# A deformable-convolution and linear-attention kernel: a PSUM bank for each half of the convolution, and layer 1 with its norms and exponentials moved by chunks

## Chip, core and metric

One of the cores of a Trainium2 chip runs the kernel. The metric is the device time of one execution in microseconds; the time before is the median of three runs.

## The reference

The input `x` is 8 images of 256 channels, 64 by 64. Layer 0 adds a modulated deformable 3x3 convolution of the group-normalised image; layer 1 adds a linear attention over the 4096 pixels with a root-mean-square norm before and after it.

```python
# layer 0: xn = gn(x)
out = conv3x3(xn, w_off) + b_off                  # 27 channels: dy, dx, mask of 9 taps
sampled = bilinear(xn, ys + dy, xs + dx)          # 9 taps of every pixel
x = x + einsum('bkhw,ok->bohw', sampled * sigmoid(mask), w_conv)
# layer 1
xn = rms_norm(gn(x), g1)
q, k, v = split(einsum('oc,bchw->bohw', w_qkv, xn), 3)      # 4 heads of 32
k, v = concat([mem_k, k]), concat([mem_v, v])
q = softmax(q, over the 32) * 32 ** -0.5 ; k = softmax(k, over the pixels)
context = einsum('bhdn,bhen->bhde', k, v)
x = x + rms_norm(einsum('oc,bchw->bohw', w_out, einsum('bhde,bhdn->bhen', context, q)) + b_out, g2)
```

## The kernel before

The kernel is written by hand for each engine, with semaphores between them. `x` holds one image in SBUF, 128 partitions by 2 halves of channels. An image goes through two stages.

**The loop of layer 0** (`macros`, on each engine) has 16 macros of 12 steps; step `g` is `12 * m + j`. In a step TensorE samples one strip of the image with 6 matmuls (`sample`, L1422) into one of three banks (2, 3, 4); ScalarE copies it to fp16 (`sampled_high`, L1088), VectorE takes the remainder (`sampled_low`, L773). Beside that, the coefficients of the next macro's taps are made (`coefficients`: TensorE L1354 and L1362, ScalarE L1067 and L1074, VectorE L750 and L758), and TensorE convolves the samples of the macro before: `conv` (L1377) has 108 matmuls of 256 columns, 54 for each half of the output channels, spread over the steps of the macro by the table `cut` (0 in step 0, then 10 in most steps). Both halves are accumulated in one bank, `BANK_O` = 5. VectorE adds them to `x` and takes statistics of the sum in `add_conv` (L780, L785) behind step 11; `conv` of the next macro waits in its step 1 for that (`x1_ready`), and for the last remainder (`s_lo`). The convolution of macro 15 stands behind the loop.

**The preparation of the next image** runs inside the loop (`front` by the plan `INLINE`), for the first image ahead of it (`front_alone`, plan `ALONE`). It takes 8 chunks of 512 pixels, a new one each 16 steps (7 in `ALONE`), each through steps `k` of 0 to 14: normalise (VectorE L653), fp16 high part (ScalarE L1030), low part (VectorE L663, `k` 2 and 3), transposes to DRAM scratch (TensorE L1298, `k` 4 and 6, copies L1044 and L669), the offset convolution (L1313, `k` 5 and 6), its high and low part (ScalarE L1047 `k` 7, VectorE L729 `k` 8), `spread_out` (L1328, `k` 9) into two banks, and its readers in `k` 10 to 14 (ScalarE: Tanh L1053, Abs L1055, Relu L1059; VectorE L679 to L705). Bank 6 takes the transposes and one half of the spread, bank 7 the offset convolution and the other. In the first 13 steps the output of the image before is finished as well (`output_step`, `output_unit`), in banks 5, 6 and 7.

**Layer 1** (`layer1`) begins when the last statistics are there. Group norm (small operations), then for all 8 chunks: squares on ScalarE (L1185), the sum of two halves on VectorE (L915), column sums by one-column matmuls on TensorE (L1511); then one square root and one reciprocal for all. Only then come the chunks of `w_qkv` (L1537, four tiles each), copied out with the inverse norm as scale (L1205, L1207), with the softmax of the queries inside each chunk: maxima, subtraction and maxima of the keys on VectorE (L944, L946, L948), Exp on ScalarE (L1212), sum, reciprocal and product on VectorE (L950, L952, L954), transposes back (L1526) and a copy (L1194). Behind the last chunk the maxima of the keys are reduced and spread (L957 to L968), then for each chunk VectorE shifts the keys (L976), ScalarE takes their Exp (L1221) and TensorE adds to the context (L1554). L1568 closes that sum, and four small steps lead to `m2` (L994), which the output needs.

The order of all of it is the order of the code on each engine.

## Time and profile before

| | us |
|---|---|
| median of 3 runs (4311.83 to 4314.62) | 4313.57 |
| the profiled execution | 4316.23 |
| its span in the trace | 4314.4 |
| TensorE matmuls busy | 3839.8 (89%) |
| TensorE weight loads busy | 3194.2 (74%) |
| VectorE busy | 3026.4 (70%) |
| ScalarE busy | 2348.6 (54%) |
| mean granted clock of TensorE | 0.944 |

One image of the middle, the second, runs through its loop from 697.1 to 1093.5, through the convolution of its last macro to 1107.6, through layer 1 to 1205.2, and the loop of the next begins at 1218.7; an image takes 521.5 us. In the rows, PE is TensorE's matmuls and PEld its weight loads, DVE is VectorE, ACT is ScalarE. In brackets behind a row of the timeline stands how long the engine had been idle before it, and what ended that.

### The profile page before, as it was taken

What the parts mean: (1) busy time and instruction counts of PE and PEld (TensorE: products, weight loads), DVE (VectorE), ACT (ScalarE), POOL (GpSimd) and SP (SyncE); (2) the same over time, 40 slices, a digit from 0 to 9 for tenths busy, and PEclk for the clock granted to TensorE, in tenths of its full rate; (3) what the DMA queues carried; (4) which work ended last, traced back from release to release, by engine and by line L of the source; (5) the groups of instructions that cost most, each with busy time, mean ns of one, the idle gap of its engine ahead of it and who ended that gap; (6) DMA issues with size and microseconds to landing.
All of it is one profiled execution on the core that took longest, in us unless ns stands there. A gap on an engine that the chain in (4) does not pass through costs nothing.

```text
span 4314.4 us, 86665 instructions
## 1 busy us (share of the span) xinstructions
PE 3839.8 (89%) x35313; PEld 3194.2 (74%) x35313; DVE 3026.4 (70%) x6193; ACT 2348.6 (54%) x4929; POOL 11.8 (0%) x21
## 2 busy tenths in 40 slices
PE   2699988999889998999889998899988999889987
PEld 1388767877678776877768777687776877679975
DVE  5777757777567775777658775677757777567646
ACT  0455546555565554655456554655546555465545
POOL 0000000000000000000000000000000000000000
PEclk7799989999899998999979999899989999899988
DMA  4343212433034320433204331053311433023211
GB/s 126 126 137 96 89 32 88 137 103 99 16 115 125 110 86 7 145 116 106 76 5 160 108 108 61 32 161 109 98 42 62 148 103 103 28 76 95 91 40 40
DMA packets 318655, 388.69 MB, mean 90 GB/s; under 512 B 20398, under 2 KB 251310, under 8 KB 317966
## 3 DMA queue, kind: packets, MB, share of 16 engines
q1 hardware_dynamic: 318250, 383.07, 27.9%
q8 instruction: 281, 4.60, 0.4%
q14 instruction: 124, 1.02, 0.1%
HBM read 314.11 MB, written 68.88 MB: 89 GB/s over the span
## 4 chain that ended last, share of the span: by engine, by line
PE 60%; DVE 22%; ACT 11%; issue 5%; DMA 1%; SPq 0%; DVEq 0%; ACTq 0%; POOL 0%
PE bank L1377 21%; PE bank L1422 11%; PE bank L1537 8%; PE bank L1313 5%; DVE work L773 4%; DVE work L750 3%; ACT work L1088 2%; PE bank L1400 2%; PE bank L1554 2%; PE bank L1354 2%; PE bank L1511 2%; PE bank L1390 2%; PE bank L1298 2%; DVE x L780 2%; PE bank L1362 2%
## 5 line engine op out<-in xcount | busy, mean ns | idle before, releaser
L1377 PE MATMUL bank<-work,wt 128*128 128x256 f16 x13824 | 1725.6, 272 | 59.9 <-DVE x L780 59.7
L1377 PEld LDWEIGHTS bank<-work,wt 128*128 128x128 f16 x13824 | 1325.0, 97 | 203.4 <-issue 63.1
L773 DVE TENSOR_TENSOR work<-bank,work 128x360 f16<-128x360 f32 (+1 forms) x1536 | 846.9, 551 | 387.9 <-ACT work L1088 376.5
L1088 ACT ACTIVATE work<-bank 128x360 f16<-128x360 f32 (+1 forms) x1536 | 747.3, 487 | 473.7 <-PE bank L1422 448.5
L1422 PE MATMUL bank<-work 128*128 128x180 f16 (+1 forms) x9216 | 1001.6, 246 | 1.9 <-issue 0.9
L1422 PEld LDWEIGHTS bank<-work 128*128 128x128 f16 x9216 | 775.7, 97 | 54.7 <-issue 33.9
L1074 ACT ACTIVATE work<-work 128x512 f16<-128x512 f32 (+1 forms) x640 | 375.4, 586 | 502.6 <-DVE work L750 502.6
L750 DVE SCALAR_TENSOR_TENSOR work<-work,bank 128x512 f32<-128x512 f32 (+1 forms) x640 | 401.2, 627 | 228.6 <-ACT work L1067 204.6
L1067 ACT ACTIVATE work<-bank,small 128x512 f32<-128x512 f32 (+1 forms) x640 | 409.9, 640 | 276.9 <-PE bank L1354 264.2
L758 DVE SCALAR_TENSOR_TENSOR work<-work 128x512 f16<-128x512 f32 (+1 forms) x640 | 404.9, 633 | 53.2 <-ACT work L1074 49.6
L1537 PE MATMUL bank<-wqkvt,work 128*128 128x384 f32 x1024 | 360.6, 509 | 3.0 <-ACT c L1189 3.0
L1537 PEld LDWEIGHTS bank<-wqkvt,work 128*128 128x128 f32 x1024 | 199.8, 200 | 136.0 <-issue 21.4
L1362 PE MATMUL bank<-vhat,pick_y 128*128 128x128 f16 x2304 | 235.3, 220 | 9.0 <-DVE work L750 7.7
L1313 PE MATMUL bank<-work,wofft 128*32 128x504 f16 (+1 forms) x3456 | 243.2, 398 | 0.0
L1354 PE MATMUL bank<-dxw,pick_x 128*128 128x256 f16 x1152 | 232.6, 275 | 4.9 <-ACT work L1067 4.9
L1362 PEld LDWEIGHTS bank<-vhat,pick_y 128*128 128x128 f16 x2304 | 176.7, 98 | 38.8 <-DVE work L750 21.4
L1400 PEld LDWEIGHTS bank<-work 128*128 128x128 f32 x1024 | 134.4, 201 | 94.1 <-issue 72.5
L1400 PE MATMUL bank<-work 128*128 128x128 f32 x1024 | 150.2, 292 | 56.5 <-DVE x L813 42.6
L780 DVE SCALAR_TENSOR_TENSOR x<-bank,wall,x 128x256 f32<-128x256 f32 x256 | 111.1, 475 | 91.7 <-PE bank L1377 90.8
L1313 PEld LDWEIGHTS bank<-work,wofft 128*32 128x32 f16 x3456 | 91.9, 100 | 106.3 <-issue 27.7
L1511 PE MATMUL bank<-ones,work 128*128 128x1 f32 x512 | 114.4, 353 | 61.9 <-DVE work L915 61.9
L1511 PEld LDWEIGHTS bank<-ones,work 128*128 128x128 f32 x512 | 111.6, 328 | 64.7 <-DVE work L915 64.7
(162 smaller groups left out, 3449.3 us busy)
## 6 DMA issues: line engine op xcount, KB each, us to landing
work<-xt_scratch SPq DMA_DIRECT2D x1536, 128.0 KB
work<-in_x_dram SPq DMA_DIRECT2D x64, 512.0 KB, 4.3
xt_scratch<-work SPq DMA_DIRECT2D x128, 256.0 KB, 3.4
x<-in_x_dram SPq DMA_DIRECT2D x64, 512.0 KB, 5.7
out_dram<-x SPq DMA_DIRECT2D x64, 512.0 KB, 3.0
work<-in_x_dram SPq DMA_DIRECT2D x48, 640.0 KB, 4.2
work<-in_x_dram SPq DMA_DIRECT2D x16, 576.0 KB, 6.0
x<-in_L_conv_w_conv_dram SPq DMA_DIRECT2D x1, 2304.0 KB, 10.2
```

Of the source, the lines that this page charges most:

```text
L750: nc.vector.scalar_tensor_tensor(a_full[:, 0:n], t_abs[:, 0:n], 1.0, bank[BANK_HY][:, 0:n], ALU.subtract, ALU.mult).then_inc(s("a_full"), 1)
L758: nc.vector.scalar_tensor_tensor(lo, a_full[:, 0:n], 0.0, hi, ALU.max, ALU.subtract).then_inc(s("a_lo"), 1)
L773: nc.vector.tensor_tensor(lo, src, hi, ALU.subtract).then_inc(s("s_lo"), 1)
L1067: nc.scalar.activation(t_abs[:, 0:n], bank[BANK_HX][:, 0:n], ACT.Abs, bias=small[:, 0:1], scale=1.0 / SX).then_inc(s("hx_read"), 1)
L1074: nc.scalar.activation(hi, a_full[:, 0:MP * len(TAPS[f])], ACT.Relu).then_inc(s("a_hi"), 1)
L1088: nc.scalar.activation(hi, src, ACT.Copy).then_inc(s("s_hi"), 1)
L1313: ins = mm(dst[:, :, a0:a1], wofft[:, e, a, :], src[:, :, a0 + dx:a1 + dx], start=e < 4 and (a, b) == (0, 0), stop=e + 4 >= KK * NH and (a ...
L1362: ins = mm(dst[:, :, y, :], pick_y[:, k, y, :], src[:, :, y, :], start=True, stop=True, skip_group_check=True)
L1377: ins = mm(bank[BANK_O][:, oh * MP:(oh + 1) * MP].rearrange("p (u n) -> p u n", u=MB), wt[:, k * NH + half, a, oh * P:(oh + 1) * P], S[par ...
L1400: ins = mm(bank[BANK_T][:, h * UP + t * P:h * UP + (t + 1) * P], ow[m % 3][:, t * C + h * P:t * C + (h + 1) * P], odiag[m % 2][:, t * P:(t ...
L1422: ins = mm(dst, xt[:, u, t, a * C + h * P:a * C + (h + 1) * P], src, start=h == 0 and (a, b) == (0, 0), stop=(a, b) == PASSES[-1], skip_gr ...
L1537: ins = mm(bank[t][:, 0:3 * HID], an[n % 2][:, h, t * P:(t + 1) * P], wqkvt[:, h, :], start=h == 0, stop=h == NH - 1)
```

## The change

The first part is in layer 0. The halves of `conv` accumulate in a bank each (5 and 7), and each is added by itself: half 0 behind step 7 of the same macro, half 1 behind step 1 of the next one. The inline preparation gives bank 7 up and does all in bank 6, one use behind the other; its chunks have 24 steps and follow each other by 15, so that the last nine of one stand beside the first nine of the next. The two halves of `spread_out` stand in steps `k` 15 and 19, with Abs and Relu behind the first and Tanh (`k` 20) behind the second. The transposes of the next chunk (`k` 5, the same step `g`) wait for that Tanh. The plan `ALONE` uses banks 6, 7, 2 and 3 and keeps its spacing.

The second part is in layer 1. A first part runs over the chunks with squares two chunks ahead of the copies and sums, root and reciprocal one ahead, and ends each chunk with the maxima and the subtraction; a second part does Exp of the queries, their sums and products, the transposes, and beside them the keys and the context.

```diff
+INLINE = Plan(17, 5, 58, 15, 5, 6, 7, 8, (10, 11), 12, 13, 15, 16, 19, 20, 23, (6, 6, 6, 6))
+ALONE = Plan(0, 1, 14, 7, 4, 5, 6, 7, (5, 6), 7, 8, 9, 10, 9, 11, 14, (6, 7, 2, 3))
-    BANK_HX, BANK_HY, BANK_S, BANK_O = 0, 1, (2, 3, 4), 5
+    BANK_HX, BANK_HY, BANK_S, BANK_O = 0, 1, (2, 3, 4), (5, 7)
...
# VectorE, layer 0
+        def add_conv(i, m, h):
+            done, added = ("conv_half", "conv_done")[h], ("x1_half", "x1_ready")[h]
+            dve.wait_ge(s(done), i * NM + m + 1 + 2)
+            v = x[:, h, ds(m * MP, MP)]
+            nc.vector.scalar_tensor_tensor(v, bank[BANK_O[h]][:, 0:MP], wall[:, 0, 3:4], v, ALU.mult,
+                                           ALU.add).then_inc(s(added), 1)
+            dve.wait_ge(s(added), i * NM + m + 1 + OPEN)
+            nc.vector.bn_stats(st[1][:, h, ds(m, 1), :], v).then_inc(s(f"st1_ready{h}"), 1)
...
-                if m >= 1 and j == NJ - 1:
+                if m >= 1 and j == 7:
-                    add_conv(i, m - 1)
-            add_conv(i, NM - 1)
+                    add_conv(i, m - 1, 0)
+                if m >= 2 and j == 1:
+                    add_conv(i, m - 2, 1)
+            add_conv(i, NM - 2, 1)
+            for h in range(NH):
+                add_conv(i, NM - 1, h)
...
# TensorE, layer 0
+                if c == 0:
+                    pe.wait_ge(s("x1_half"), G + OPEN)
+                if c == CONV_HALF:
+                    pe.wait_ge(s("x1_ready"), G + OPEN)
...
         def transposes(n, c, t, plan):
             if t == 0:
                 pe.wait_ge(s("xn_lo"), (n * NC + c + 1) * NH)
-                pe.wait_ge(s("r_act"), n * NC + c + OPEN)
-                pe.wait_ge(s("r_read"), n * NC + c + OPEN)
+                pe.wait_ge(s("xt_copied1"), n * NC + c)
+                if plan is INLINE:
+                    pe.wait_ge(s("r_tanh"), n * NC + c + OPEN)
...
# VectorE, layer 1
+            for n in range(NC):
+                if n + 1 < NC:
+                    normalized(n + 1)
+                if n + 2 < NC:
+                    summed(n + 2)
+                if n + 1 < NC:
+                    inverse_norm(n + 1)
+                maxima(n)
...
+            for n in range(NC):
...
+                nc.vector.tensor_tensor(ekx[u].rearrange("p (t d) -> p t d", t=4), kv[:, 4 * n:4 * n + 4, 0:HID],
...
+                if n + 2 < NC:
+                    softened(n + 2)
...
# ScalarE, layer 1
+            squares(0)
+            squares(1)
+            root(0)
+            for n in range(NC):
+                if n + 2 < NC:
+                    squares(n + 2)
+                act.wait_ge(s("rnorm"), i * NC + n + 1)
+                for t in range(4):
...
+                    if t == 1 and n + 1 < NC:
+                        root(n + 1)
...
# TensorE, layer 1
+            sums(0)
             for n in range(NC):
                 pe.wait_ge(s("an_ready"), i * NC + n + 1)
                 for t in range(4):
...
+                    if t == 0 and n + 1 < NC:
+                        sums(n + 1)
```

`softened(n)` is the sum, reciprocal and product of the queries' softmax, `maxima(n)` the three operations L944, L946 and L948.

How the order moves, at three places. VectorE, image 0, the end of a macro in the loop; before, both halves stand behind the sample of step 11 (bank 4), ahead of the next macro's first coefficients:

```order
L773 TENSOR_TENSOR work<-bank3,work 128x2x18x10
L641 BN_STATS stats0<-work 128x6 x2
L773 TENSOR_TENSOR work<-bank4,work 128x2x18x12
L780 SCALAR_TENSOR_TENSOR x<-bank5,wall,x 128x256 x2
L785 BN_STATS stats1<-x 128x6 x2
L750 SCALAR_TENSOR_TENSOR work<-work,bank1 128x512
L773 TENSOR_TENSOR work<-bank2,work 128x2x18x12
```

After, half 0 stands alone behind the sample of step 7, and nothing stands behind that of step 11 (the last row but one):

```order
L776 TENSOR_TENSOR work<-bank3,work 128x2x18x10
L784 SCALAR_TENSOR_TENSOR x<-bank5,wall,x 128x256
L787 BN_STATS stats1<-x 128x6
L753 SCALAR_TENSOR_TENSOR work<-work,bank1 128x256
L776 TENSOR_TENSOR work<-bank4,work 128x2x18x10
L761 SCALAR_TENSOR_TENSOR work<-work 128x256
L776 TENSOR_TENSOR work<-bank2,work 128x2x18x10
L776 TENSOR_TENSOR work<-bank3,work 128x2x18x10
L641 BN_STATS stats0<-work 128x6 x2
L776 TENSOR_TENSOR work<-bank4,work 128x2x18x12
L753 SCALAR_TENSOR_TENSOR work<-work,bank1 128x512
```

TensorE, image 0, steps 77 and 78 of the loop after the change, where one chunk of the preparation hands bank 6 to the next: L1389 is the second half of the spread, L1349 the transposes of the next chunk, L1447 the convolution (4 matmuls of half 0 in bank 5, 6 of half 1 in bank 7), L1494 the samples:

```order
L1494 MATMUL bank4<-work 128x216 x6
L1447 MATMUL bank5<-work,wt 128x256 x10
L1389 MATMUL bank6<-work,spread16 128x512 x2
L1418 MATMUL bank0<-dxw,pick_x 128x256 x2
L1426 MATMUL bank1<-vhat,pick_y 128x2x64 x4
L1494 MATMUL bank2<-work 128x216 x6
L1447 MATMUL bank5<-work,wt 128x256 x4
L1447 MATMUL bank7<-work,wt 128x256 x6
L1349 MATMUL bank6<-ident16,work 128x128 x8
L1494 MATMUL bank3<-work 128x180 x6
```

Before, the two halves of the spread stood together, and no transposes followed for ten steps. ScalarE, layer 1 of image 0, the first chunks after the change, where L1225 are the squares, L1232 a root, L1244 and L1246 the copies of a tile (before, all 16 squares stood ahead of one root and all copies):

```order
L1216 ACTIVATE gst<-gst 128x2
L1225 ACTIVATE work<-x,gst 128x512 x4
L1232 ACTIVATE c<-bank 128x4
L1225 ACTIVATE work<-x,gst 128x512 x2
L1244 ACTIVATE work<-bank,c 128x128
L1246 ACTIVATE work<-bank,c 128x256
L1244 ACTIVATE work<-bank,c 128x128
L1246 ACTIVATE work<-bank,c 128x256
L1232 ACTIVATE c<-bank 128x4
L1244 ACTIVATE work<-bank,c 128x128
```

The Exp of the queries (with its table load) now follows behind the last of these copies.

## Rows read from the trace of the kernel before

**Rows 1.** Windows (us, busy of each engine, granted clock): the loop of image 1
```profile
697.00:1093.50 396.50, 375.34 (x3942) 322.02 (x3940) 308.73 (x632) 233.41 (x482) 0.00 (x0) 1.00 0.37 118
```

**Rows 2.** Waits of TensorE in that loop: us in total, times, longest
```profile
PE bank L1377 <- DVE x L780: 7.2, 9, 2.2
PE bank L1298 <- DVE work L663: 5.4, 8, 1.0
PE bank L1328 <- DVE work L729: 3.9, 3, 1.3
```

**Rows 3.** Timeline (start, us): samples, ScalarE and convolution at steps 108 and 123
```profile
916.09 1.18 PE L1422 MATMUL bank<-work 128*128 128x216 f16 x12
916.85 0.53 ACT L1088 ACTIVATE work<-bank 128x432 f16<-128x432 f32 x1
...
949.24 1.25 PE L1377 MATMUL bank<-work,wt 128*128 128x256 f16 x10
951.39 0.45 ACT L1088 ACTIVATE work<-bank 128x360 f16<-128x360 f32 x1
```

**Rows 4.** Groups of instructions: Tanh of the preparation and its table load
```profile
L1053 ACT ACTIVATE work<-bank,bias_r 63x512 f32<-63x512 f32 x64 | 43.0, 672 | 6.7 <-PE bank L1328 6.6
L1053 ACT ACT_TABLE_LOAD x8 | 10.3, 1283 | 0.1
```

**Rows 5.** Timeline: VectorE at the end of the loop and behind the last convolution
```profile
1094.09 0.61 DVE L773 TENSOR_TENSOR work<-bank,work 128x432 f16<-128x432 f32 x1 [1.07 <-ACT work L1088]
1094.61 0.86 DVE L780 SCALAR_TENSOR_TENSOR x<-bank,wall,x 128x256 f32<-128x256 f32 x2
...
1107.61 0.88 DVE L780 SCALAR_TENSOR_TENSOR x<-bank,wall,x 128x256 f32<-128x256 f32 x2 [11.35 <-PE bank L1377]
1108.52 0.75 DVE L785 BATCH_NORM_STATS2 stats<-x 128x6 f32<-128x256 f32 x2
```

**Rows 6.** Timeline: squares of one chunk
```profile
1119.28 1.52 ACT L1185 ACTIVATE work<-x,gst 128x512 f32<-128x512 f32 x2 [1.28 <-PE bank L1511]
```

**Rows 7.** Windows of L1511 alone: the stage of the sums
```profile
1117.30:1133.60 16.30, 14.29 (x64) 13.95 (x64) 0.50 0.00 1
```

**Rows 8.** Timeline: chunks of the projection, and the last one
```profile
1134.35 6.01 PE L1537 MATMUL bank<-wqkvt,work 128*128 128x384 f32 x11 [0.38 <-ACT c L1189]
...
1152.82 0.60 PE L1526 MATMUL bank<-ident,work 128*128 128x128 f32 x4
...
1175.65 5.33 PE L1537 MATMUL bank<-wqkvt,work 128*128 128x384 f32 x16
```

**Rows 9.** Windows: six chunks of the projection, the second to the seventh
```profile
1141.80:1175.60 33.80, 33.80 (x121) 20.55 (x120) 27.15 (x48) 23.81 (x61) 0.00 (x0) 1.00 0.00 1
```

**Rows 10.** Windows of L1554 alone: the context matmuls at either clock
```profile
1190.90:1196.80 5.90, 5.83 (x27) 5.86 (x28) 0.50 0.00 0
1196.90:1201.50 4.60, 4.59 (x39) 4.25 (x37) 1.00 0.01 4
```

**Rows 11.** Timeline: VectorE and TensorE behind the last projection chunk
```profile
1181.78 0.69 DVE L944 TENSOR_REDUCE c<-work 128x16 f32<-128x512 f32 x1 [1.79 <-ACT work L1207]
...
1183.89 0.69 DVE L950 TENSOR_REDUCE c<-work 128x16 f32<-128x512 f32 x1
...
1185.50 1.03 DVE L957 TENSOR_REDUCE work<-work 128x128 f32<-128x512 f32 x1
...
1187.09 0.29 DVE L959 TENSOR_REDUCE c<-bank 128x1 f32<-128x128 f32 x1 [0.56 <-PE bank L1545]
...
1189.03 0.29 DVE L968 COPY work<-bank 128x128 f32<-128x128 f32 x1 [0.89 <-PE bank L1547]
...
1189.47 2.68 DVE L976 TENSOR_TENSOR work<-work 128x512 f32<-128x512 f32 x4
...
1199.65 0.63 ACT L1221 ACTIVATE work<-work 128x512 f32<-128x512 f32 x1 [0.42 <-PE bank L1554]
...
1201.42 0.48 PE L1568 MATMUL bank<-memv,work 4*128 4x129 f32 x2
```

More of the change, by code:

```diff
@@ L300, in chunk_steps @@
     def chunk_steps(plan, g):
-        return [(c, g - plan.at - plan.space * c) for c in range(NC) if 0 <= g - plan.at - plan.space * c <= LAST_STEP]
+        return [(c, g - plan.at - plan.space * c) for c in range(NC) if 0 <= g - plan.at - plan.space * c <= plan.last]
     def front_end(plan):
-        return plan.at + plan.space * (NC - 1) + LAST_STEP
+        return plan.at + plan.space * (NC - 1) + plan.last
     def statistics_at(plan, g):
@@ L886, in far_macro @@
                     far_low((far * NM + m) * NO + o, o)
-                add_conv(i, m)
+                for h in range(NH):
+                    add_conv(i, m, h)
             for c in range(NC):
@@ L895, in layer1 @@
         def layer1(i):
-            dve.wait_ge(s("st1_ready"), (i + 1) * NM)
+            for h in range(NH):
+                dve.wait_ge(s(f"st1_ready{h}"), (i + 1) * NM)
             for t in range(2):
@@ new lines, in layer1, with softened @@
+            normalized(0)
+            for n in range(2):
+                summed(n)
+            inverse_norm(0)
+            for n in range(NC):
[6 more added lines that the diff above has]
+                maxima(n)
+            def softened(n):
+                u, at = n % 2, i * NC + n
+                sm, rs = c2[:, 3 * u + 1, :], c2[:, 3 * u + 2, :]
+                qd.at(i * (4 * NC) + 2 * NC + 2 * n)
@@ L1188, in layer1, with squares @@
-            act.wait_ge(s("norm_sums"), i + 1)
-            nc.scalar.activation(c1[:, 0, :], bank[2][:, 0:NB], ACT.Sqrt).then_inc(s("norm_sqrt"), 1)
-            act.wait_ge(s("rnorm"), i + 1)
-            def q_back(n):
+            def squares(n):
+                u = n % 2
+                act.wait_ge(s(f"sq_used{u}"), i * (NC // 2) + n // 2 + OPEN)
+                for h in range(NH):
+                    ins = nc.scalar.activation(sq[u][:, h, :], x[:, h, n * CH:(n + 1) * CH], ACT.Square,
+                                               bias=gst[1][:, 10, h:h + 1], scale=gst[1][:, 9, h:h + 1])
+                ins.then_inc(s(f"sq_ready{u}"), 1)
@@ new lines, in q_exponential @@
+            def q_exponential(n):
+                act.wait_ge(s("q_shifted"), i * NC + n + 1)
+                v = q_soft[:, n * CH:(n + 1) * CH]
+                nc.scalar.activation(v, v, ACT.Exp).then_inc(s("q_exp"), 1)
+            for n in range(3):
+                q_exponential(n)
+            act.wait_ge(s("kdiag_ready"), i + 1)
+            nc.scalar.activation(ekm[:, 0:MEM], memk[:, :], ACT.Exp, bias=c2[:, 6, 3:4]).then_inc(s("ekm_ready"), 1)
+            for n in range(NC):
+                u = n % 2
+                act.wait_ge(s("k_shifted"), i * NC + n + 1)
+                act.wait_ge(s(f"ctx_done{u}"), i * (NC // 2) + n // 2 + OPEN)
+                nc.scalar.activation(ek[u], ekx[u], ACT.Exp).then_inc(s(f"ek_ready{u}"), 1)
+                if n + 3 < NC:
+                    q_exponential(n + 3)
@@ L1317, in offsets, with spread_out @@
                 ins.then_inc(s("off_ready"), 1)
-        def spread_out(n, c):
+        def spread_out(n, c, e, plan):
             pe.wait_ge(s("off_copied"), n * NC + c + 1)
-            pe.wait_ge(s("xt_copied1"), n * NC + c + 1)
             if isinstance(n, int):
                 pe.wait_ge(s("off_low"), n * NC + c + 1)
-            for e, b in enumerate((BANK_F0, BANK_F1)):
-                if isinstance(n, int):
-                    for part in range(2):
-                        ins = mm(bank[b][:, :], spread16[:, e, :], off_hl[part], start=part == 0, stop=part == 1)
-                else:
-                    ins = mm(bank[b][:, :], spread[:, e, :], offs[:, c * CH:(c + 1) * CH], start=True, stop=True)
-            ins.then_inc(s("r_ready"), 1)
+            if e == 0 and plan is ALONE:
+                pe.wait_ge(s("r_act"), n * NC + c + OPEN)
+                pe.wait_ge(s("r_read"), n * NC + c + OPEN)
+            if e == 1 and plan is INLINE:
+                pe.wait_ge(s("r_act"), n * NC + c + 1 + OPEN)
+                pe.wait_ge(s("r_read"), n * NC + c + 1 + OPEN)
+            if e == 1 and plan is ALONE:
+                pe.wait_ge(s("r_tanh"), n * NC + c + OPEN)
+            dst = bank[plan.banks[2 + e]]
+            if isinstance(n, int):
+                for part in range(2):
+                    ins = mm(dst[:, :], spread16[:, e, :], off_hl[part], start=part == 0, stop=part == 1)
+            else:
+                ins = mm(dst[:, :], spread[:, e, :], offs[:, c * CH:(c + 1) * CH], start=True, stop=True)
+            ins.then_inc(s(("r_ready", "m_ready")[e]), 1)
         def front(n, g, plan):
```

322 lines of the change are left out of this document (147 added, 175 removed).

## The prediction

> **What bounds the kernel now.** I read the share of each engine first, then windows over the stages of one image, then in each stage what TensorE waits for, and last the timeline where a stage ends. An image takes 521.5 us: 396.5 in the loop, 14 in the last convolution, 97.6 in layer 1, 13.5 until the next loop. In the loop TensorE's matmuls are busy 375.3 of 396.5 us at the full granted clock (1.00), VectorE 308.7, ScalarE 233.4 [rows 1]. So TensorE bounds it, and the most that any edit of waits can give there is the 21.2 us in which it idles. Of these, three waits hold 16.5 us [rows 2]: the convolution behind the addition of the one before (7.2), the transposes behind the low part (5.4), the spread behind the low part of the offsets (3.9). The reader is to see that each is a wait of at most 2.2 us for VectorE, and that they come a few times in 192 steps.
>
> In layer 1 one engine after the other sets the pace. From 1117.3 TensorE does 64 one-column matmuls in 16.3 us at a granted clock of 0.50 [rows 7]; nothing of the projection has begun, though its inputs need the group norm alone. Then the projection runs from 1134.35 to 1181.0 [rows 8], TensorE without a gap (33.8 of 33.8 us), VectorE 27.2, ScalarE 23.8 [rows 9]. Behind it comes a chain that is mostly VectorE's, until the last context matmul at 1201.4 [rows 11].
>
> **The sum.** It is made against the profiled execution's own 4316.2 us, which lies 2.7 above the median of 4313.6.
>
> *The convolution's halves.* No instruction is added: two additions and two statistics of a macro stand apart, 108 matmuls go to two banks. In the loop the 7.2 us of waiting for the addition go: half 0 is added behind step 7 and used again in step 1 of the next macro, half 1 behind step 1 and used in step 6. What stays in step 1 is the wait for the last remainder, which VectorE now makes without 1.6 us of addition and statistics behind it. At the end of the loop the last convolution started when the addition ended, at 1095.47; the remainder that it also needs was there at 1094.70 [rows 5]: 0.8 us. Behind it only one addition and one statistics are left of two each, 0.88 and 0.75 us [rows 5]: 0.8 us. That makes 1.6 us for each of 8 images: **-12.6**.
>
> *The preparation.* Its instructions are the same, and the loop has room for them: it ends in step 186 as before. Its chunks now leave two steps between low part and transposes and two between the low part of the offsets and the spread, where it was one, and a step is 2.07 us; the 5.4 and 3.9 us go. With the addition that makes 16.5 us in each of the 7 loops that have a preparation (in the eighth the convolution did not wait but at its end). What comes in their place is new: at seven places of a loop TensorE's transposes wait for the Tanh that ScalarE does in the same step, behind the copy of that step's sample. Behind the transposes in TensorE's queue stand the next step's coefficients and samples, and so everybody. The trace has no such wait, but shows where the two engines stand. In step 108 the sample ends at 916.8 and no convolution follows in a step 0; ScalarE is through with its copy at 917.4 [rows 3], Tanh is 0.67 [rows 4]: 1.3 us of waiting. In step 123 the convolution ends at 950.5 and ScalarE's copy at 951.8 [rows 3]: 2.1. The kindest case is a step with 10 matmuls of convolution (1.25 us) and a copy that starts with the end of the sample, some 0.2. Once in a loop the table load of 1.28 us [rows 4] is in it too. So the price is between 7 x 0.2 + 1.3 = 2.7 and 7 x 2.1 + 1.3 = 16 us a loop. I take 7 x 1.5 with the load in it, 10.5, nearer to the two rows than to the kind case, since VectorE's crowded steps (`k` 15 to 18, where the next chunk's normalisation and low parts fall beside the readers of the spread) now come two steps ahead of the handoff, and ScalarE's copies wait on coefficients from VectorE. Net 6.0 us a loop, for 7 loops: **-42** (ends -97 and -4).
>
> The preparation of the first image keeps its spacing and its chain; I give it nothing.
>
> *Layer 1, first part.* Before, from 1117.3 to 1181.0: 63.7 us. A projection chunk takes 5.63 us (six in 33.8) [rows 9], of which four transposes are 0.5 [rows 8], so 5.1. The 46.6 us of eight chunks are 8 x 5.1, 7 x 0.5 and 2.3 that the low clock costs at the start. After, the transposes are gone from it and the column sums are in it: at the low clock eight matmuls take 1.8 us [rows 7], at the full one as many with 129 columns take 0.94 (39 in 4.59 us; 27 took 5.83 at 0.50) [rows 10]. So 1.8 + 8 x 5.1 + 7 x 0.94 + 2.3 = 51.5 us: 12.2 less. The other engines are covered: a chunk is now 6.0 us long, and ScalarE's work in it goes from 4.0 us [rows 9] by 1.5 of squares [rows 6] less 1.2 of Exp and copy to 4.3, VectorE's from 4.5 by some 1.0 of sums and small steps less 1.6 of softmax [rows 11] to 3.9. Were that cover gone, a chunk would cost its excess over 6.0. For 8 images: **-98**.
>
> *Layer 1, second part.* Before, from the end of the projection (1181.0) to the last context step (1201.4): 20.4 us. After, counted from the end of the projection, VectorE's rows in the new order [rows 11]: 0.8 until the last tile is copied, 2.1 for the last maxima (1181.78 to 1183.89), 1.0 for the reduction of the keys' maxima, 1.6 for the first softmax product (1183.89 to 1185.50), 1.5 for the four small steps and the copy without their waits for TensorE, which the products cover, 1.6 for the second product, then eight shifts of 0.67 and six products of 1.6 between them, 15.1; 0.7 for the last Exp, 1.4 for eight context matmuls between either clock [rows 10]: 25.8 us, 5.4 more. The Exp table load lies beside maxima and reduction. Bounds: 5.0 with the last context at the full clock; if the clock stays low, TensorE paces it with 8 x 1.75 and 6 x 1.1 (four transposes at about twice the 0.6 of rows 8, an estimate) from 9.4 us on, 30.4 in all, 10.0 more. I take the first, for the full clock came back in the contexts before as well. For 8 images: **+43** (ends +40 and +80).
>
> Sum: -12.6 - 42 - 98 + 43 = -109. So the profiled execution would be 4207 and the median **4204 us**.
>
> **A rule weighed.** From 1190.9 to 1196.8 the granted clock was 0.50, the level of 1.2 GHz, after TensorE had had little to do since 1181, and it came back to 1.00 under the contexts [rows 10]. The Trainium skill (TensorE: Matmul & The Clock Gate, HAM oscillation) says that bursts with waits between them are each begun at the low clock and pay for the change every time. It speaks against the second part: by it the sum would have the +80 for the +43.
>
> **Rivals.** *The handoff eats the loop's gain.* The wait for Tanh costs 2.1 us each as in step 123: -4 for -42, **4242**. For it: ScalarE lagged that much behind a crowd of VectorE, and crowds now come before each handoff. Against: five of seven handoffs are in steps with a convolution, and the lag in step 108 was 0.6.
>
> *The second part at the low clock.* The rule above as a mechanism of this kernel: contexts and transposes come each 2.3 us with gaps between, and TensorE stays at 1.2 GHz: **4241**. For it the quiet before it; against it that a context and four transposes fill 1.5 of 2.3 us even at the full clock.
>
> *More than forecast.* TensorE's weight loads are busy 322.0 of 396.5 us in the loop [rows 1]. The Trainium skill (Perfetto Trace Analysis, Identifying the Most-Contended Engine) holds this the better measure of how near TensorE is to its limit, which would leave more than the 21 us of gaps. In rows: all handoffs at 0.2 us give -97 for -42, **4149**.
>
> *Slower: the first part at the low clock.* The column sums kept TensorE busy 14.3 of 16.3 us and the granted clock stayed 0.50 [rows 7]; it rose only under the projection. Now such sums stand in every chunk. If they keep it down, the 51.5 us become some 95 (a matmul at 0.50 took 0.216 us where it took 0.118 at 1.00 [rows 10]), +350 over 8 images: **4554**. It decides from about 27 us more of low clock an image, which cost the 13.7 us that an image gains. Against it: the sums are under a sixth of a chunk, and transposes in that place left the clock at 1.00 for 33.8 us [rows 9].
>
> That the change does not do what it says is excluded by the order of the instructions.
>
> **How the numbers follow.** The forecast, both parts paying, has 0.60, the handoff 0.17, the low clock in the second part 0.10, the larger gain 0.08, the slower rival 0.05. The range takes the first four with the bounds of the handoff and of the second part, not both at their worst: 4150 to 4275. A difference of 0.2%, 9 us, is about what a measurement of this kernel can tell. Faster by more than that: 0.93, leaving some for a sum of small new waits; same 0.02; slower 0.05.
>
> **What would show it.** The waits of the convolution's first matmul, of the transposes behind the low part and of the spread are gone from TensorE's waits in a loop, and the transposes wait for Tanh instead, 7 times, 8 to 13 us. A loop takes 390 us. The projection ends 51 to 52 us after the first column sum, its chunks 6.0 us apart, the granted clock at 1.00 from its first chunk on. The last context step comes 25 to 27 us behind it, with VectorE nearly without a gap. Layer 1 is 7 to 8 us shorter. The prediction is wrong if the loop does not shorten, if a projection chunk is above 6.3 us, or if the second part takes 30.

## The result: 4266.6 us, 1.1% faster, less than half of the forecast gain

Four runs of the changed kernel have a median of 4266.57 us (4264.52 to 4268.59), four of the kernel before 4313.94 us (4311.83 to 4314.62): a ratio of 0.9893, with a 95% interval of 0.9881 to 0.9905. The profiled execution took 4267.43 us against 4316.23, 48.8 us less. The forecast was 4204 us. The page after:

```profile
span 4265.6 us, 87196 instructions
PE 3805.8 (89%) x35297; PEld 3169.1 (74%) x35297; DVE 3058.0 (72%) x6305; ACT 2365.4 (55%) x4985; POOL 11.8 (0%) x21
```

I cut both traces at the same instructions of each image and added up the stages over all 8 images:

| stage | forecast, us | measured, us |
|---|---|---|
| up to the first loop (preparation of the first image) | 0 | -9.6 |
| the 8 loops | -42 | **+23.4** |
| last convolution and what follows to the first column sum | -12.6 | -13.1 |
| layer 1, first part (first column sum to end of projection) | -98 | -82.4 |
| layer 1, second part (to the last context step) | +43 | +40.7 |
| from there to the next loop | 0 | -7.7 |
| sum | -109 | -48.7 |

**The loop** was to become 6.0 us shorter, and is longer: 401.3 to 401.5 us in images 1, 5 and 6, and 398.8 to 398.9 in images 2 to 4, where it was 396.4 to 396.8. These are its windows in images 1 and 2, in the columns of [rows 1] (the last three are the granted clock, the DMA share and GB/s), and TensorE's waits in image 2 (us in total, times, longest):

```profile
683.40:1084.90 401.50, 378.80 (x3940) 326.31 (x3938) 312.92 (x632) 235.69 (x481) 0.00 (x0) 0.98 0.35 116
1201.50:1600.30 398.80, 376.14 (x3940) 324.73 (x3938) 312.24 (x630) 235.83 (x482) 0.00 (x0) 0.99 0.35 117
```

```profile
PE bank L1349 <- ACT work L1094: 15.5, 7, 4.2
PE bank L1472 <- DVE x L814: 4.2, 7, 0.7
PE bank L1426 <- DVE work L753: 2.0, 3, 0.8
PE bank L1398 <- DVE gst L525: 1.0, 1, 1.0
```

The three waits of [rows 2], 16.5 us, are gone from the list. In their place stands one, transposes behind Tanh, of 15.5 us in seven pieces (in image 1: 2.1, 3.0, 1.3, 4.2, 0.7, 3.0, 1.3). The full rate of the clock is gone too: 1.00 in [rows 1], now 0.98 and 0.99. The trace shows 13.7 us at 1.2 GHz in the loops of 401.3 to 401.5, and 6.8 in those of 398.8 to 398.9: the 6.9 us of low clock between them go with 2.6 us of loop, all of it (2.66) in TensorE's busy time. In image 1 the spells of low clock stand behind the wait of 2.1 us, the first of 3.0 and that of 4.2; the other four waits, the second of 3.0 us among them, have none. The kernel before had such a spell too, of 3.4 us, in two of its eight loops (images 0 and 5, from 323.1 and 2927.4), each behind a wait of 2.2 us for the addition; [rows 1] is an image without one.

This is the longest handoff, from image 1's timeline (start, duration, engine, line; in brackets the idle time before and what ended it):

```profile
935.76 0.59 PE L1389 MATMUL bank<-work,spread 128*128 128x512 f16 x2
...
936.77 1.15 PE L1447 MATMUL bank<-work,wt 128*128 128x256 f16 x9
...
938.11 0.82 DVE L663 TENSOR_TENSOR work<-work 128x640 f16<-128x640 f32 x1
938.85 0.48 DVE L784 SCALAR_TENSOR_TENSOR x<-bank,wall,x 128x256 f32<-128x256 f32 x1
...
939.36 0.43 DVE L787 BATCH_NORM_STATS2 stats<-x 128x6 f32<-128x256 f32 x1
939.71 0.67 DVE L753 SCALAR_TENSOR_TENSOR work<-work,bank 128x512 f32<-128x512 f32 x1
...
940.41 0.63 ACT L1114 ACTIVATE work<-work 128x512 f16<-128x512 f32 x1 [4.54 <-DVE work L753]
940.95 0.46 ACT L1128 ACTIVATE work<-bank 128x360 f16<-128x360 f32 x1
941.07 0.69 DVE L761 SCALAR_TENSOR_TENSOR work<-work 128x512 f16<-128x512 f32 x1 [0.25 <-ACT work L1114]
941.30 0.67 ACT L1094 ACTIVATE work<-bank,bias_r 63x512 f32<-63x512 f32 x1
...
942.11 1.01 PE L1349 MATMUL bank<-ident,work 128*128 128x128 f16 x8 [4.20 <-ACT work L1094]
```

The bracket of the first ACT row carries the reading: **ScalarE idled for 4.54 us with Tanh in its queue**, whose input had been there since the spread of 935.8 to 936.4. Ahead of Tanh stood a coefficient (L1114) that waited for VectorE's L753, and that stood behind a low part, an addition and a statistic, the last two put there by this very change. They are not the whole of it: VectorE worked without a gap from 935.5 on, 4.2 us, of which addition and statistic are 0.9; most of the rest are two low parts of the next chunk (L663) and a reader of the spread (L693), which stand side by side since the chunks overlap. So the wait is no matter of how long Tanh and a copy take; it is three queues in a row.

The kernel before shows the same wait of ScalarE at half the size, in step 123 of [rows 3]: a coefficient (L1074) waits for VectorE's L750, which stands behind a reader of the spread (L701) and a sample's remainder, and the copy of [rows 3] stands behind it.

```profile
949.81 0.41 DVE L701 CAST vhat<-work 63x512 f16<-63x512 f32 x1
950.14 0.67 DVE L750 SCALAR_TENSOR_TENSOR work<-work,bank 128x512 f32<-128x512 f32 x1
...
950.85 0.63 ACT L1074 ACTIVATE work<-work 128x512 f16<-128x512 f32 x1 [1.99 <-DVE work L750]
```

In the changed kernel TensorE, behind the 4.20 us, ran its eight transposes in 1.01 us; they take 0.62 in a row further down, for here the granted clock was 0.50 from 940.4 to 947.3:

```profile
942.10:945.50 3.40, 3.39 (x24) 3.02 (x25) 0.88 (x3) 1.27 (x3) 0.00 (x0) 0.50 0.05 21
...
949.00:952.40 3.40, 3.40 (x41) 3.19 (x39) 2.30 (x5) 2.32 (x4) 0.00 (x0) 1.00 0.44 131
```

TensorE was busy without a gap in both windows and did 24 matmuls in one and 41 in the other, though they are not of the same mix. The Trainium skill (TensorE: Matmul & The Clock Gate, Architectural detail) calls ScalarE and VectorE strict first-in first-out queues; by that, the trace agrees, Tanh could not pass L1114.

**The end of the loop** answers to [rows 5]: one addition and one statistic at 1086, before the last convolution's result, and one behind its end:

```profile
1085.48 0.61 DVE L776 TENSOR_TENSOR work<-bank,work 128x432 f16<-128x432 f32 x1 [1.06 <-ACT work L1128]
1086.00 0.47 DVE L784 SCALAR_TENSOR_TENSOR x<-bank,wall,x 128x256 f32<-128x256 f32 x1
...
1098.14 0.48 DVE L784 SCALAR_TENSOR_TENSOR x<-bank,wall,x 128x256 f32<-128x256 f32 x1 [4.95 <-PE bank L1447]
1098.66 0.43 DVE L787 BATCH_NORM_STATS2 stats<-x 128x6 f32<-128x256 f32 x1
```

**Layer 1** in image 1, TensorE's timeline, then windows over the first chunk and a half of the projection, the rest of it, and the two halves of the second part:

```profile
1107.24 1.87 PE L1584 MATMUL bank<-ones,work 128*128 128x1 f32 x8 [5.93 <-DVE work L925]
1108.97 2.91 PE L1596 MATMUL bank<-wqkvt,work 128*128 128x384 f32 x4
1111.67 1.71 PE L1584 MATMUL bank<-ones,work 128*128 128x1 f32 x8
1113.23 7.09 PE L1596 MATMUL bank<-wqkvt,work 128*128 128x384 f32 x14
...
1120.80 0.95 PE L1584 MATMUL bank<-ones,work 128*128 128x1 f32 x8
```

```profile
1108.97:1117.90 8.93, 8.93 (x21) 5.60 (x22) 2.28 (x7) 3.10 (x8) 0.00 (x0) 0.50 0.00 1
1117.90:1161.20 43.30, 43.26 (x166) 27.40 (x164) 24.43 (x50) 28.06 (x75) 0.00 (x0) 1.00 0.00 1
...
1161.20:1176.00 14.80, 8.36 (x36) 7.28 (x37) 13.49 (x28) 8.62 (x16) 0.00 (x0) 0.65 0.00 0
1176.00:1186.20 10.20, 8.62 (x67) 7.44 (x65) 8.02 (x16) 6.75 (x13) 0.00 (x0) 1.00 0.01 2
```

The chunks' first tiles start at 1108.97, 1119.51, 1125.56, 1131.62 and so on to 1155.83: a period of 6.05 us, as forecast, behind a first chunk of 10.54. From 1117.9 on TensorE is busy for 43.26 of 43.30 us at 1.00 with the column sums in every chunk (0.95 us each, 0.94 forecast). What is missing of the first part's gain lies ahead of that: 53.9 us from the first sum to the end of the projection (1.73 and 52.2), forecast 51.5, and the 2.4 us more are the first chunk at the low clock. The forecast had the granted clock at 1.00 from the first chunk on; it was 0.50 for the first chunk and a part of the second.

### The profile page after: what moved, and what is told of

Read it like the earlier page. It is cut to its first block, busy times and chain, and to the rows that moved or that the text cites. A ratio compares the mean times of both kernels' runs of the same rounds, so it can differ in the third digit from the quotient of the medians.

```text
span 4265.6 us, 87196 instructions
## 1 busy us (share of the span) xinstructions
PE 3805.8 (89%) x35297; PEld 3169.1 (74%) x35297; DVE 3058.0 (72%) x6305; ACT 2365.4 (55%) x4985; POOL 11.8 (0%) x21
## 4 chain that ended last, share of the span: by engine, by line
PE 71%; DVE 17%; ACT 6%; issue 4%; DMA 1%; SPq 0%; DVEq 0%; ACTq 0%; POOL 0%
PE bank L1447 29%; PE bank L1494 15%; PE bank L1596 9%; PE bank L1366 5%; PE bank L1418 2%; PE bank L1426 2%; PE bank L1472 2%; DVE work L753 2%; PE bank L1349 2%; PE bank L1462 2%; DVE work L776 2%; PE bank L1584 2%; DVE work L663 1%; ACT work L1138 1%; DVE work L761 1%
## 5 line engine op out<-in xcount | busy, mean ns | idle before, releaser
L1447 PE MATMUL bank<-work,wt 128*128 128x256 f16 x13824 | 1740.1, 274 | 2.3 <-DVE work L776 2.3
L1447 PEld LDWEIGHTS bank<-work,wt 128*128 128x128 f16 x13824 | 1336.0, 98 | 139.1 <-DVE work L776 4.5
L1494 PE MATMUL bank<-work 128*128 128x180 f16 (+1 forms) x9216 | 1013.1, 247 | 1.4 <-DVE work L776 0.6
L1128 ACT ACTIVATE work<-bank 128x360 f16<-128x360 f32 (+1 forms) x1536 | 749.4, 488 | 458.9 <-PE bank L1494 426.0
L1494 PEld LDWEIGHTS bank<-work 128*128 128x128 f16 x9216 | 782.9, 98 | 61.0 <-issue 24.9
L1114 ACT ACTIVATE work<-work 128x512 f16<-128x512 f32 (+1 forms) x640 | 375.3, 586 | 415.8 <-DVE work L753 414.4
L753 DVE SCALAR_TENSOR_TENSOR work<-work,bank 128x512 f32<-128x512 f32 (+1 forms) x640 | 400.9, 626 | 261.2 <-ACT work L1107 256.8
L1596 PE MATMUL bank<-wqkvt,work 128*128 128x384 f32 x1024 | 372.8, 520 | 0.0
L1426 PE MATMUL bank<-vhat,pick_y 128*128 128x128 f16 x2304 | 235.8, 221 | 19.8 <-DVE work L753 19.5
L1426 PEld LDWEIGHTS bank<-vhat,pick_y 128*128 128x128 f16 x2304 | 180.4, 99 | 47.5 <-DVE work L753 31.6
L1349 PE MATMUL bank<-ident,work 128*128 128x128 f16 x1024 | 84.3, 230 | 127.2 <-ACT work L1094 108.3
L1244 ACT ACTIVATE work<-bank,c 128x128 f32<-128x128 f32 x256 | 93.6, 366 | 164.1 <-PE bank L1596 164.1
L784 DVE SCALAR_TENSOR_TENSOR x<-bank,wall,x 128x256 f32<-128x256 f32 x256 | 121.8, 476 | 82.3 <-PE bank L1447 82.1
L1349 PEld LDWEIGHTS bank<-ident,work 128*128 128x128 f16 x1024 | 68.1, 103 | 148.2 <-issue 96.8
```

The lines of the kernel that those rows point to most:

```text
L753: nc.vector.scalar_tensor_tensor(a_full[:, 0:n], t_abs[:, 0:n], 1.0, bank[BANK_HY][:, 0:n], ALU.subtract, ALU.mult).then_inc(s("a_full"), 1)
L1114: nc.scalar.activation(hi, a_full[:, 0:MP * len(TAPS[f])], ACT.Relu).then_inc(s("a_hi"), 1)
L1128: nc.scalar.activation(hi, src, ACT.Copy).then_inc(s("s_hi"), 1)
L1426: ins = mm(dst[:, :, y, :], pick_y[:, k, y, :], src[:, :, y, :], start=True, stop=True, skip_group_check=True)
L1447: ins = mm(bank[BANK_O[oh]][:, 0:MP].rearrange("p (u n) -> p u n", u=MB), wt[:, k * NH + half, a, oh * P:(oh + 1) * P], S[par][b][:, half, ...
L1494: ins = mm(dst, xt[:, u, t, a * C + h * P:a * C + (h + 1) * P], src, start=h == 0 and (a, b) == (0, 0), stop=(a, b) == PASSES[-1], skip_gr ...
```

## The experiments

All were timed against the kernel before in the same session, whose medians were 4311.8 to 4314.1 us. None leaves out or changes anything of the computation. Theory A is that the loop lost its gain to the handoff, by ScalarE's lag in its own queue and the clock that falls behind the waits.

**The two parts apart.** `l0_alone` has the change's layer 0 and layer 1 as before; `l1_alone` the reverse (`layer1` of all three engines exchanged between the kernels).

> The change's layer 0 with layer 1 as before. Theory A (the parts are independent, and what the loop lost is the wait of the transposes for Tanh and low clock behind it): a loop takes 399 to 401 us as in the changed kernel, the transposes wait some 15 us for Tanh in each, the first image's preparation is 9.6 us shorter; in all 4310 to 4320. Theory B (the loop got longer because layer 1 leaves it in another state, say the clock or the output's start): the loop is back at 390 us, and in all 4240 to 4260.

> The change's layer 1 with layer 0 as before. Theory A: layer 1 shorter by 10 us in its first part and longer by 5 in its second, the loop at 396.5 as before; in all 4265 to 4280. Theory B: the loop becomes longer here too, in all 4295 or more.

`l0_alone`: 4316.06 us, ratio 1.0009 (0.9999 to 1.0018), no difference. `l1_alone`: 4262.31 us, 0.9882 (0.9865 to 0.9899), a little below the 4265 expected. The two differences, +1.9 and -51.8, add up to the whole change's -47.4 within 3 us, so the parts hardly act on each other. Layer 0's part is worth nothing in all: its loops are 398.8 to 401.2 us (6.8 to 13.7 us of low clock), and its convolutions' ends and the first image's start give back what they cost. The whole gain is layer 1's; in `l1_alone` the loops stay at 396.4 us and the second part is 25.1. The handoff's wait is there without layer 1's change:

```profile
PE bank L1313 <- ACT work L1067: 15.4, 7, 4.2
```

**The handoff, four ways.** `tanh_earlier` moves the second half of the spread and its Tanh one step ahead, so that a step lies between Tanh and the transposes; `turn_later` moves the transposes and their copies one step back; `space16` gives the chunks 16 steps for 15 and begins the first earlier; `tanh_first` leaves the plan alone and lets ScalarE do Tanh at the head of its step.

```diff
-INLINE = Plan(17, 5, 58, 15, 5, 6, 7, 8, (10, 11), 12, 13, 15, 16, 19, 20, 23, (6, 6, 6, 6))
+INLINE = Plan(17, 5, 58, 15, 5, 6, 7, 8, (10, 11), 12, 13, 15, 16, 18, 19, 23, (6, 6, 6, 6))  # tanh_earlier
+INLINE = Plan(17, 5, 58, 15, 6, 7, 8, 9, (10, 11), 12, 13, 15, 16, 19, 20, 23, (6, 6, 6, 6))  # turn_later
+INLINE = Plan(17, 4, 52, 16, 5, 6, 7, 8, (10, 11), 12, 13, 15, 16, 19, 20, 23, (6, 6, 6, 6))  # space16
```

```diff
# tanh_first: ScalarE, ahead of the step's coefficients and sample
+                if not last:
+                    for c, kk in chunk_steps(INLINE, g):
+                        if kk == INLINE.used_m:
+                            tanh_part((i + 1) * NC + c, INLINE)
```

> The changed kernel with the second half of the spread and its Tanh one step earlier (18 and 19 for 19 and 20), so that a step of 2.07 us lies between Tanh and the transposes that wait for it. Theory A: the waits of 0.7 to 4.2 us (15.5 a loop) shrink to under 3, the clock stays at 1.00 in the loop, a loop takes 382 to 387 us, in all 4150 to 4180. Rival (TensorE meets ScalarE and VectorE a step later in any case): other waits take their place, a loop of 394 or more, in all 4225 or more.

> The changed kernel with the transposes and their copies one step later (6 to 9 for 5 to 8), Tanh where it is. Theory A: as with Tanh a step earlier, a loop of 382 to 387 us and in all 4150 to 4180, a little more if the offset convolution now waits for the second copy. Rival: a loop of 394 or more, in all 4225 or more.

> The changed kernel with chunks of the preparation 16 steps apart as before the change, begun at step 52 (statistics every 4 steps), so that Tanh stands in the step ahead of the next transposes. Theory A (the handoff in one step is the loop's whole loss): a loop of 385 to 390 us, in all 4155 to 4195. Rival (the last nine steps of a chunk beside the first nine of the next crowd VectorE, whatever the handoff): a loop of 394 or more, 4225 or more.

> The changed kernel, steps as they are, but ScalarE does Tanh at the head of its step, ahead of the coefficients and the sample copy of that step. If the handoff's wait is ScalarE's lag in its own queue, the seven waits lose the copy and, in odd steps, the wait for VectorE's coefficients: 15.5 us a loop fall to 4 to 9, the low clock in the loop is gone or nearly, in all 4170 to 4215. Rival (Tanh itself with its table load is the wait, or ScalarE is late by more than a step): 12 us or more stay, 4245 or more.

| kernel | median, us | ratio (95%) | loop, us | low clock in it, us |
|---|---|---|---|---|
| `tanh_earlier` | 4157.77 | 0.9636 (0.9614 to 0.9659) | 385.3 | 0 |
| `turn_later` | 4187.68 | 0.9710 (0.9694 to 0.9726) | 387.8 to 389.6 | 0 to 3.4 |
| `space16` | 4146.43 | 0.9614 (0.9594 to 0.9633) | 385.1 | 0 |
| `tanh_first` | 4159.40 | 0.9644 (0.9628 to 0.9660) | 385.3 | 0 |

(Loops and clock are those of images 1 to 6.) One step between Tanh and transposes gives 109 us, from two numbers in the plan; 103 us of them are in the loops of the profiled executions. Waits and window of `tanh_earlier`'s loop in image 2:

```profile
PE bank L1472 <- DVE x L814: 4.2, 7, 0.7
PE bank L1426 <- DVE work L753: 2.6, 4, 0.8
PE bank L1349 <- DVE work L663: 2.5, 5, 0.7
PE bank L1349 <- ACT work L1094: 1.1, 1, 1.1
```

```profile
1169.20:1554.50 385.30, 373.26 (x3941) 322.45 (x3939) 311.46 (x630) 235.10 (x481) 0.00 (x0) 1.00 0.37 121
```

TensorE idles for 12.0 us where it was 22.7, and its matmuls are busy for 373.3 where they were 376.1 to 378.8: the wait and the clock come back together. Against this loop of the same layout the low clock had cost 2.9 and 5.5 us. `tanh_first` says which part of the handoff was at fault. Tanh is as long as before and stands in the same step; it only no longer stands behind that step's coefficients (L1114) and the copy of its sample (L1128). The edit does not part the two, but the copy is 0.46 us of the handoff above and the coefficient's wait 4.54. The same handoff (L1397 is the spread, L1072 Tanh, L1118 the coefficient, L1357 the transposes in that kernel's numbers):

```profile
912.22 0.59 PE L1397 MATMUL bank<-work,spread 128*128 128x512 f16 x2
...
912.91 0.68 ACT L1072 ACTIVATE work<-bank,bias_r 63x512 f32<-63x512 f32 x1 [0.58 <-PE bank L1397]
...
915.45 0.62 PE L1357 MATMUL bank<-ident,work 128*128 128x128 f16 x8 [1.08 <-DVE work L663]
...
916.87 0.63 ACT L1118 ACTIVATE work<-work 128x512 f16<-128x512 f32 x1 [3.28 <-DVE work L753]
```

ScalarE still waits 3.28 us for VectorE, but the transposes no longer wait for that. I had expected 4170 to 4215 of this one; it did as well as the step between, so the wait was ScalarE's queue and nothing of the spread or of Tanh itself. `turn_later` keeps 3.6 us of handoff wait in three places, has single waits of up to 2.3 us for a coefficient (L753), and came out above its 4150 to 4180. `space16` went below its 4155 to 4195, its loops hardly better than `tanh_earlier`'s (385.1). Their profiled executions differ by 17 us, and 16 of these lie in the projection, 49.2 to 49.3 us in six of its images against 52.4 to 52.5 in five of the other's. The four runs of either kernel spread over 14 and 17 us, so smaller differences between such versions tell nothing.

**Is the second bank of the convolution worth anything?** `one_bank_conv` is `tanh_earlier` with both halves in bank 5 and both additions behind step 11, as before the change; only the preparation's one bank stays.

```diff
-    BANK_HX, BANK_HY, BANK_S, BANK_O = 0, 1, (2, 3, 4), (5, 7)
+    BANK_HX, BANK_HY, BANK_S, BANK_O = 0, 1, (2, 3, 4), (5, 5)
...
-                if m >= 1 and j == 7:
+                if m >= 1 and j == NJ - 1:
                     add_conv(i, m - 1, 0)
-                if m >= 2 and j == 1:
-                    add_conv(i, m - 2, 1)
-            add_conv(i, NM - 2, 1)
+                    add_conv(i, m - 1, 1)
...
# TensorE, before the first matmul of a macro's convolution
                     pe.wait_ge(s("x1_half"), G + OPEN)
-                if c == CONV_HALF:
                     pe.wait_ge(s("x1_ready"), G + OPEN)
...
```

> The kernel with Tanh one step earlier (4158 us), but with both halves of the convolution in bank 5 and added together behind step 11, as before the change; the preparation stays on bank 6. It prices the first part's own aim. Theory A: the convolution again waits for the addition, some 7 us in a loop, and layer 1 starts 1.6 us later, in all 4210 to 4225. Rival: with the preparation spread over more steps VectorE is no longer late there, and only the 1.6 us come back, 4168 to 4175.

Measured 4241.70 us, 0.9834 (0.9818 to 0.9851): 84 us above `tanh_earlier`, more than expected. The loops take 392.0 us, 6.7 more, the last one 334.2 (329.5), and from there to the first column sum it is 2.4 us more in each image. Its loop shows the old wait again:

```profile
PE bank L1444 <- DVE x L784: 7.7, 8, 1.5
```

So the banks pay about what the forecast gave them (7.2 us a loop and 1.6 an image): between the profiled executions these stages hold 70 of 79 us, and most of the rest lies between layer 1 and the next loop (17.0 us for 14.9). The fault was in what paid for them.

**The column sums.** `sums_after` is `tanh_earlier` with the first chunk's column sums behind the first tile of the projection and the second's behind its third, so that TensorE starts with matmuls of 384 columns.

```diff
-            sums(0)
...
-                    if t == 0 and n + 1 < NC:
+                    if n == 0 and t == 0:
+                        sums(0)
+                    if t == (2 if n == 0 else 0) and n + 1 < NC:
                         sums(n + 1)
```

> The kernel with Tanh one step earlier, and in layer 1's first chunk the column sums behind its first and third projection tile instead of ahead of it. Theory C (one-column matmuls do not bring the clock up, the projection does, and the sums ahead of and inside the first chunk only delay that): the clock rises 2 to 4 us sooner, an image is 1.5 to 3 us shorter, in all 4135 to 4147. Rival: the clock rises at the same time as before whatever stands ahead, and only the 0.8 us of an earlier start are won, or nothing: 4150 to 4160.

4152.66 us, 0.9628 (0.9612 to 0.9644), above the 4135 to 4147 expected. From the end of the last convolution to the end of the projection a middle image takes 58.5 to 58.6 or 61.1 to 61.5 us, in `tanh_earlier` 59.9 or 63.1 to 63.2: a gain of 1.3 to 2 us, and still two sizes. So that order does not decide when the clock rises, and the loss of the first chunk is not settled by it.

**The first image's preparation.** The change's plan `ALONE` puts the two halves of the spread in banks 2 and 3, and the readers of the first half wait for that half alone. `alone_both` is `tanh_earlier` with one wait more on VectorE and ScalarE: for both halves, as before. One run, without an interval.

> The kernel with Tanh one step earlier; in the first image's preparation the readers of the spread wait for both halves, as before the change. The loop begins at 190.1 us there and at 198.7 in the kernel before. Theory E (the earlier reader is half a microsecond a chunk, and that lets the clock stay up for more of it): the loop begins at 196 to 199. Rival (only the half spread itself): at 193 to 195; or no part of it: 190.

4163.66 us; the first loop begins at 197.8 us where it was 190.1 in `tanh_earlier` and 189.1 after the change. The windows of that stage (before, after, `alone_both`; granted clock third from the right):

```profile
101.80:182.90 81.10, 53.88 (x518) 23.12 (x519) 59.66 (x97) 34.18 (x49) 0.00 (x0) 0.79 0.26 86
```

```profile
104.00:173.80 69.80, 46.13 (x519) 20.78 (x520) 59.71 (x97) 33.45 (x49) 0.00 (x0) 0.88 0.29 100
```

```profile
104.00:173.80 69.80, 46.08 (x452) 20.30 (x452) 53.50 (x88) 29.98 (x45) 0.00 (x0) 0.79 0.28 92
```

In the same 69.80 us TensorE did 519 matmuls at 0.88, and 452 at 0.79 with the wait back. So the readers that start at the first half are worth nearly 8 of the 9.6 us. It is one run, but far from the rest: in the nine other kernels with the change's `ALONE` and in the changed one the first loop begins at 188.0 to 191.1. How much of the 8 us is the wait and how much the clock that goes with it is not parted.

**A faster version.** `combined` takes `space16`, `tanh_first` and `sums_after` together; `combined_pool` moves the eight shifts of the keys (`ekx` from `kv` and `kmb`) from VectorE, which bounds the second part, to GpSimd, which was nearly idle (11.8 us in the whole kernel).

```diff
-                nc.vector.tensor_tensor(ekx[u].rearrange("p (t d) -> p t d", t=4), kv[:, 4 * n:4 * n + 4, 0:HID],
+                nc.gpsimd.tensor_tensor(ekx[u].rearrange("p (t d) -> p t d", t=4), kv[:, 4 * n:4 * n + 4, 0:HID],
```

> The three edits in one: chunks 16 steps apart from step 52, Tanh at the head of its step, the first column sums behind the first projection tiles. If each acts as shown alone, the loop stays at 385 us (both handoff edits remove the same wait and do not add up) and the first part of layer 1 is 0.8 to 2 us shorter an image: in all 4125 to 4150, the fastest so far. Rival: the clock in layer 1 is down for longer in some images whatever the order, 4150 to 4160, no better than the spacing alone.

> The same with the eight shifts of the keys in layer 1's second part done by GpSimd instead of VectorE. Theory D (VectorE's row of shifts and products paces the second part, 15.1 of its 25.1 us): 5.4 us leave that row; if a shift takes GpSimd under 1.6 us the second part falls to 20 to 22 us an image, 25 to 40 us less than the combined kernel. Rival: GpSimd's shift takes 2 us or more and sets the pace: the second part is as long or longer, equal or slower than the combined kernel.

`combined`: 4141.40 us, 0.9605 (0.9592 to 0.9618), inside its 4125 to 4150. `combined_pool`: **4124.11 us, 0.9564 (0.9549 to 0.9579)**, the fastest of all. The shifts there, and the queries' products, which VectorE does beside them (mean ns behind the comma):

```profile
L512 POOL TENSOR_TENSOR work<-work 128x512 f32<-128x512 f32 x64 | 94.3, 1502 | 530.1 <-DVE work L1017 527.0 <-ACT work L1282 3.0
```

```profile
L999 DVE TENSOR_TENSOR work<-work,c 128x512 f32<-128x512 f32 x64 | 48.4, 755 | 2.2
```

A shift takes 1.50 us where VectorE took 0.69, and the second part still falls from 25.1 us to between 22.2 and 23.4. The gain is 17 us, not the 25 to 40 expected: VectorE gives up 5.5 us an image, and gets 2 to 3 back. In image 2 the eight shifts run on GpSimd in one piece, 11.95 us from 1629.31 on, where VectorE's row of shifts and products was forecast at 15.1, and the last Exp waits 0.48 us for the last of them: GpSimd now sets the pace there. The Trainium skill (GPSIMD Engine Reference, Engine selection) advises against element by element work with two inputs on GpSimd, as about twice as slow; the factor here is 2.2, and it paid all the same, since the engine was idle. The page's Key points also name contention with VectorE for operands in SBUF, and the trace fits it: VectorE's product is 0.755 us here and 0.692 in `combined`.

## Why the prediction missed, step by step

- *The convolution's halves, -12.6 in their ends*: measured -13.1, and the 7.2 us wait in the loop is gone; `one_bank_conv` brings back 7.7. Right.
- *The two waits of the preparation, 5.4 and 3.9*: gone. Right.
- *The handoff, 10.5 us a loop*: **this term failed.** It measured 15.5, at the upper bound of 16 that the forecast had set aside with a chance of 0.17, and single waits went to 4.2 where 2.1 was taken as the worst (2.0 by the rows: 951.84 and 0.67 less 950.49, which makes the bound 15.4). The bound came from steps 108 and 123 before the change. In step 123 ScalarE's lag was already a coefficient's wait of 1.99 us for VectorE, as the row above shows; it was taken as a price that stays, when the change puts low parts of the next chunk, an addition and a statistic in front of VectorE's coefficient and makes it 4.54. I had written that the crowds now come ahead of each handoff, but put them two steps ahead and gave them no price. The right question would have been what stands ahead of Tanh in ScalarE's queue, and when its input comes.
- *A cost that no term had*: the clock in the loop. I took 1.00 for granted because [rows 1] showed it, though two other loops of the kernel before had a spell at 1.2 GHz behind a wait of 2.2 us. Waits of up to 4.2 us brought 6.8 to 13.7 us at 1.2 GHz into each of the loops 0 to 6. TensorE's busy time rose from 375.3 to 376.1 and 378.8, and with the handoff mended (`tanh_earlier`) it is 373.3 at 1.00, so the low clock itself cost 2.9 and 5.5 us; why the new layout is busy for 2.0 us less than the old at the same clock is not shown. The rule weighed in the prediction (the Trainium skill, TensorE: Matmul & The Clock Gate, HAM oscillation) was held against layer 1 alone. By it a loop that gets new waits was a place to look as well; the trace agrees in part, as three of the seven waits of image 1 had low clock behind them.
- *The remainder of the loop's miss.* From the 6.0 us that a loop was to gain to the 2.3 and 5.1 that it lost (images 2 and 1) it is 8.3 and 11.1 us: 5.0 by the handoff, 0.8 and 3.5 by the busy time as against [rows 1], and 2.5 by small waits that were shorter or not there before (L1426 2.0 for 0.5, L1398 1.0).
- *Layer 1, first part, 51.5 us*: 53.9 in most images. Period 6.0 (6.05), sums at the full clock 0.94 (0.95): right. The start was taken as 2.3 us for the low clock, from before, where the engine had done 16.3 us of sums ahead of the projection. Now it starts the projection nearly at once and stays at 0.50 until 1117.9, 10.7 us from the first sum. That is the other mis-sized term, 15.6 us in all.
- *Second part, 25.8 us*: 25.1. Right within 0.7. VectorE's shifts and products follow each other by 2.21 us (2.27 forecast). The clock fell to 0.50 behind 1165.7 for 10.2 us and came back under the contexts, so the rival at the low clock did not come. (Its bound adds up to 30.0 us and +77, not 30.4 and +80.)
- *The first image's preparation, 0*: -9.6, by the readers that no longer wait for both halves and the higher clock that goes with it. Missed, since I took an unchanged spacing for an unchanged chain. The -7.7 to the next loop go with the clock too: in image 1 the spell of 1.2 GHz there lasts 3.4 us, where it was 10.2. That part was not tried by itself.
- *The slower rival*, sums that hold the clock down through the projection, did not come: 1.00 from 1117.9 to 1161.2.

The rival of the handoff had the right mechanism, ScalarE late behind VectorE's crowd, and nearly the right price, though by seven equal waits of 2.1 us and not by waits of 0.7 to 4.2. It gave 4242, 25 us too little: the loop's clock and small waits and the first part of layer 1 came on top, and the first image's preparation and the shorter way to the next loop took some off.

What stays open: with the column sums first, the projection takes 49.2 to 49.6 us where the clock rises 4.5 to 5.4 us behind the first work of the column sums, and 51.3 to 52.5 where it rises 8.8 to 11.3 us behind it. `space16` had the short form in six images of eight, `one_bank_conv` in none. No experiment showed what decides it, and up to 16 us of the differences between the good versions lie there.

## What to carry to other kernels

When a buffer is shared by work that was apart before, price the handoff by the queue of its last reader: what stands ahead of that reader on its engine, and whom that waits for, not by how long reader and copy take. Put a step between last reader and next writer, or the reader at the head of its step. And where TensorE runs at the full clock with few waits, a new wait of a few microseconds can cost more than its length: here 15.5 us of them in a loop brought 2.9 to 5.5 us of low clock's cost with them.

## What the runs showed of the hardware

- Seven waits of 0.7 to 4.2 us, 30 us and more apart in a loop with little other idle time, brought 6.8 to 13.7 us at 1.2 GHz into it; with six of them gone (`tanh_earlier`) there was none. Every spell that began inside a loop of the kernels before and after the change stood behind a wait of 2.1 us or more, but not every such wait had one.
- In the preparation of the first image readers that wait for one half of the spread instead of both moved the granted clock from 0.79 to 0.88 in the same stage, and 8 us with it.
- 1.50 us for a subtraction of 128x512 f32 on GpSimd, 0.69 on VectorE, and 9% on another operation of VectorE beside it.
